# Queries, keys and features go from SBUF straight to the matmul stacks for the first chunks, and the semaphore that frees their buffer becomes another one

## The chip, the cores and the metric

One Trainium2 chip, all 8 cores, each working on one of 8 sequences with the same program; nothing passes between cores. The metric is the device time in microseconds (us) of the slowest core. "SBUF" is the on-chip memory, "PSUM banks" (A0 to E) are the 8 accumulation banks that TensorE writes. The engines are PE (TensorE), DVE (VectorE), ACT (ScalarE), POOL (GpSimd) and SP, which here only issues transfers (DMAs).

## The reference, cut to what matters

A decoder layer in three parts: attention with random features (16 heads of 16 dimensions, 24 features each), an mLSTM cross-attention, and a gated mixture of 8 experts. The change touches the first part only:

```python
qkv = (x @ Wqkv_w.T + Wqkv_b).reshape(b, l, 3, H, DH)          # x is layer-normed, l = 512
x_dash = einsum('bhld,md->bhlm', xh, proj); log_feat = x_dash - diag
q_prime = exp(log_feat - max over m) + EPS                      # k_prime: max over all keys and m
g_scores = einsum('bhmd,bhnd->bhmn', q_prime, k_prime) * SCALE + mask
l_scores = einsum('bhmd,bhnd->bhmn', q, k) * SCALE + mask
local_score = softmax(l_scores - log_norm) - where(g_scores <= 0, 0, g_scores) * g_prime_scale
out = local_score @ v + (q_prime @ cumsum(k_prime v)) * g_prime_scale
```

## The kernel before, in words

The 512 tokens of a core are 4 chunks of 128. The program has a prologue (layer norm, queries and keys, random features of all chunks), then the attention loop over chunks c = 0 to 3 with 11 steps each, then the mLSTM heads, then the experts, which fill the time from about 177 us to the end. Each engine's order is written out by hand; PSUM banks are shared by the table of groups, and engines wait on the semaphores `full_<bank>` (PE has written) and `evac_<bank>` (the reader is done).

Names that the change and the prediction touch:

- Products that need more than one pass's precision keep a high and a low part. `qk_high(t)` (ACT) and `qk_low(t)` (DVE) write them for queries and keys of chunk t into `qkhl`; `features_high(c, w)` (ACT) and `features_low(c, w)` (DVE) write them for the features of chunk c (w = 0 queries, 1 keys) into `fhl`, a single buffer (an alias of `split_2`) that every chunk reuses. So chunk c + 1 may be written only when chunk c has left it.
- The score matmuls want a "stack": for each head the partitions hold high, low, high (queries) against high, high, low (keys). `qs`, `ks` hold it for the dot products and `qfs`, `kfs` for the features (in traces all are `split`). As the heads lie along partitions in `qkhl` and `fhl`, the data takes a way over DRAM: SP stores it (`qk_dram`, `f_dram`) and loads it rearranged (`load_dots`, `load_features`), in two halves of 8 heads each.
- Semaphores: `qk_stored`, `f_stored` (a store has landed), `qs_loaded[half]`, `fs_loaded[half]` (the stack's half has landed), `fh_ready` (ACT wrote a high part).
- In the loop step s of chunk 0 PE does `scores(1, s)` (dot products of the next chunk, L1569 and L1574), `feature_scores(0, s)` (L1585), then the transposes of the probabilities (L1595) and, at steps 0, 1, 4 and 5, one chunk of the context (L1507 into bank E). Bank E is also that of the key features of chunk 1, which `features_low(1, 1)` must have read. The second half of a stack is first needed at step 4.
- DVE in a step: `maxima` (L1152), then `features_part` (L1177). DVE does `features_low(1, 0)` and `features_low(1, 1)` ahead of the first of them, after `denominator(0)` (L1145, L1147) and `scales(0)`. ACT does `features_high(1, ·)` (L827) ahead of `scores_exp(1, 0)` (L841).
- `squares(t)` (ACT, L800) feeds the sums of squares; `qk_high(t)` is L807.
- `FILLERS` are matmuls whose result is overwritten (L1496), placed by `begin(name)` ahead of the wait of their group.

Of the kernel before, what the change touches and what calls it, by code (L numbers as in the profile page):

```python
# [13 lines left out]
P = 128  # L14
# [12 lines left out]
FROWS = 3 * MP  # L27
# [214 lines left out]
FILLERS = {("x1T", 0): 5, ("s", 1, 0): 8, ("sg", 0, 0): 10, ("s", 2, 0): 8, ("sg", 1, 0): 6, ("sg", 2, 0): 6, ("sg", NT - 1, HP - 1): 6, ("pT", NT - 1, HP - 1): 8,  # L242
# [5 lines left out]
def decoder_kernel(nc, x, ctx, wqkv, bqkv, proj, wo, bo, igk, igb, fgk, fgb, onw, wg, bg, w1, b1, w2, b2, out):  # L248
    assert 4 * PCOLS == H * 2 * P and 2 * PCOLS == NT * H * MP
    qk_dram = nc.dram_tensor("qk_dram", [NT, 4, 2, P, P], F32, kind="Internal").ap()  # L250
    f_dram = nc.dram_tensor("f_dram", [NT, 2, NHALF, 2, P, NG // 2, P], F32, kind="Internal").ap()

    with ExitStack() as stack:
# [110 lines left out]
        ut = sb("ut", [P, NG, M, HG])  # L364
# [149 lines left out]
        def buffer_free(eng, e, j):  # L514

            if e >= EARLY:
                u = max(i for i, unit in enumerate(UNITS) if unit[0] == e - 2)
                eng.wait_ge(down_full, FIRST_STEP[u] + unit_steps(u))
            elif e == 0 and j < KC:
                wait_full(eng, "s", NT - 1, HP - 1)  # L520
            elif e == 0 or j < KC:
                wait_full(eng, "sg", NT - 1, HP - 1)
            else:
                for half in range(NHALF):
                    eng.wait_ge(f_stored[half], 32 * NT)
                wait_full(eng, "pv", NT - 1)
# [4 lines left out]
        def _(sp):  # L531
# [8 lines left out]
            def load_dots(c, half):  # L540

                if half == 0:
                    sp.wait_ge(qk_stored[c], 16)
                if c:
                    wait_full(sp, "s", c - 1, H // 4 * (half + 1) - 1)
                hs = slice(HP * half, HP * (half + 1))
                for dst, j, pair, single in ((qs[:, hs, :], half, 0, 2), (ks[:, c % 2, hs, :], 2 + half, 1, 0)):
                    both, high = dst[DH * pair:DH * (pair + 2), :, :], dst[DH * single:DH * (single + 1), :, :]
                    sp.dma_start(both.bitcast(F32), qk_dram[c, j, :, :, :].rearrange("s (d h) n -> (s d) (h n)", d=DH))\
                      .then_inc(qs_loaded[half], 16)  # L550
                    sp.dma_start(high.bitcast(F32), qk_dram[c, j, 0, :, :].rearrange("(d h) n -> d (h n)", d=DH))\
                      .then_inc(qs_loaded[half], 16)

            def store_features(c):
                wait_evac(sp, "kfT", c)
                for half in range(NHALF):
                    for w in range(2):
                        sp.dma_start(f_dram[c, w, half, :, :, :, :].rearrange("s p g n -> p s (g n)"),
                                     fhl[:, w, half, :, :, :].rearrange("p s g n -> p s (g n)").bitcast(F32))\
                          .then_inc(f_stored[half], 16)  # L560

            def load_features(c, half):

                sp.wait_ge(f_stored[half], 32 * (c + 1))
                if c:
                    wait_full(sp, "sg", c - 1, H // 4 * (half + 1) - 1)
                hs = slice(HP * half, HP * (half + 1))
                for w, dst, pair, single in ((0, qfs[:, hs, :], 0, 2), (1, kfs[:, c % 2, hs, :], 1, 0)):
                    both, high = dst[MP * pair:MP * (pair + 2), :, :], dst[MP * single:MP * (single + 1), :, :]
                    src = f_dram[c, w, half, :, :, :, :].rearrange("s (m h) g n -> (s m) (h g n)", m=MP)  # L570
                    sp.dma_start(both.bitcast(F32), src).then_inc(fs_loaded[half], 16)
                    sp.dma_start(high.bitcast(F32), src[0:MP, :]).then_inc(fs_loaded[half], 16)
# [16 lines left out]
            for t in range(NT):  # L589
                wait_evac(sp, "qkT", t)  # L590
                sp.dma_start(qk_dram[t, :, :, :, :].rearrange("j s p n -> p (j s) n"),
                             qkhl_of[t].rearrange("p j s n -> p (j s) n").bitcast(F32)).then_inc(qk_stored[t], 16)
                if t == 1:
                    sp.wait_ge(stacks_cleared, 2)
                    load_dots(0, 0)
                    load_dots(0, 1)
# [3 lines left out]
            store_features(0)  # L600
            load_dots(1, 0)
            load_features(0, 0)
# [173 lines left out]
        def _(act):  # L776
# [41 lines left out]
            def features_high(c, w):  # L818
# [217 lines left out]
        def _(dve):  # L1036
# [106 lines left out]
            def denominator(c):  # L1143
                wait_full(dve, "u", c)
                nc.vector.tensor_tensor(ut[:, :, :, :], by_head(bank("u", c)[:, :]), qf[:, c, :, 0:M, :], ALU.mult).then_inc(evac_of("u", c), 1)  # L1145
                wait_evac(dve, "u", c)
                nc.vector.tensor_reduce(per_head(gsum[:, :]), ut[:, :, :, :].rearrange("p g m h -> p g h m"), AX.X, ALU.add)  # L1147
# [331 lines left out]
        def _(pe):  # L1479
# [85 lines left out]
            def scores(c, u):  # L1565
                dst = begin("s", c, u)
                if u % (H // 4) == 0:
                    pe.wait_ge(qs_loaded[u // (H // 4)], 64 * (c + 1))
# [10 lines left out]
            def feature_scores(c, u):  # L1579
                dst = begin("sg", c, u)  # L1580
                if u % (H // 4) == 0:
                    pe.wait_ge(fs_loaded[u // (H // 4)], 64 * (c + 1))
# [380 lines left out]
```

## Time and profile before

| | us |
|---|---|
| median of 3 runs | 391.74 (385.52 to 391.88) |
| the profiled execution, its time | 391.6 |
| its span on the slowest core (core 5) | 389.7 |
| spans of the 8 cores | 381.6 to 389.7 |
| PE busy on core 5 | 356.4 (91%) |
| DVE, ACT, POOL busy | 228.9, 206.6, 95.6 |

The rows come from the profiled execution. The span runs from a core's first to its last instruction; the time is 1.9 us more than the span of the slowest core. "Granted clock" is TensorE's clock as a share of full speed, 1.00 for 2.4 GHz and 0.50 for 1.2 GHz.

### The profile page before, as it was taken

The page shows a single profiled execution, that of the slowest core. Times are in us where ns is not written, and L with a number is a line of the kernel's source. Part 1 is how long each engine was busy: PE and PEld are TensorE (multiplying, and loading weights), DVE is VectorE, ACT ScalarE, POOL GpSimd, SP SyncE. Part 2 cuts the span into 40 slices and gives each one's busy share as a digit, 9 for nine tenths or more (in the row PEclk, how much of TensorE's full clock was granted, in tenths as well). Part 3 has the DMA queues.
Part 4 walks back from the last instruction along what each step waited for, and adds up shares of the span by engine and source line. Part 5 has one row for each costly group of instructions (what it writes and reads, how often), then busy time and mean ns, then how long its engine had stood idle before and what let it go on. Part 6 is the DMA issues. An engine that isn't in the chain of part 4 may idle for free.

```text
span 389.7 us, 6432 instructions; the slowest of 8 cores (381.6 to 389.7 us)
## 1 busy us (share of the span) xinstructions
PE 356.4 (91%) x2355; PEld 303.0 (78%) x2355; DVE 228.9 (59%) x498; ACT 206.6 (53%) x455; POOL 95.6 (25%) x134
## 2 busy tenths in 40 slices
PE   6986769789797879988999999999999999999996
PEld 4574657676675658877999899989899898988985
DVE  5588963587676682686566445564644626464423
ACT  4535765465664434314834446765666656566432
POOL 8512832065265352753721000000000000000000
PEclk9999995969999988998999999999999999999999
DMA  6485997574579110321210001533140423300001
GB/s 137 69 190 155 206 202 174 121 183 121 145 200 240 60 56 2 102 62 54 59 51 3 2 0 56 153 118 108 57 152 11 140 77 108 109 1 2 1 2 54
DMA packets 30737, 36.42 MB, mean 93 GB/s; under 512 B 7401, under 2 KB 26097, under 8 KB 30706
## 3 DMA queue, kind: packets, MB, share of 16 engines
q1 hardware_dynamic: 29872, 34.96, 34.6%
q10 hardware_dynamic: 834, 1.05, 1.0%
q8 instruction: 19, 0.31, 0.3%
q14 instruction: 12, 0.10, 0.1%
HBM read 29.19 MB, written 6.82 MB: 92 GB/s over the span
## 4 chain that ended last, share of the span: by engine, by line
PE 68%; DVE 11%; DMA 6%; ACT 4%; SPq 4%; issue 3%; POOL 3%; POOLq 0%; DVEq 0%
PE bankA L1794 10%; PE bankB L1814 7%; PE bankB L1794 7%; PE bankC L1814 6%; PE bankC L1794 6%; PE bankE L1814 4%; PE bankD L1814 4%; DMA split<-f_dram 3%; PE bankC L1595 2%; DMA split<-qk_dram 2%; PE bankD L1705 2%; DMA f_dram<-split 2%; PE bankD L1606 1%; PE bankB L1518 1%; PE bankE L1560 1%
## 5 line engine op out<-in xcount | busy, mean ns | idle before, releaser
L1468 DVE TENSOR_TENSOR hidr<-kf,hidr 128x512 fp32r<-128x512 f32 x64 | 44.9, 701 | 86.9 <-ACT kf L1022 86.8
L759 POOL TENSOR_TENSOR E<-E,GP 128x512 f32<-128x512 f32 (+1 forms) x32 | 37.3, 1170 | 57.7 <-DVE GP L1177 57.4
L1794 PE MATMUL bankA<-qkhl,split 128*128 128x512 f32 (+1 forms) x192 | 44.0, 367 | 0.0
L1020 ACT ACTIVATE hidr<-bankA,b1p 128x512 fp32r<-128x512 f32 (+1 forms) x32 | 20.3, 635 | 37.3 <-PE bankA L1794 37.3
L992 ACT ACTIVATE GP<-bankC 128x512 f32<-128x512 f32 (+1 forms) x32 | 17.5, 546 | 33.6 <-PE bankC L1595 33.4
L1794 PEld LDWEIGHTS bankA<-qkhl,split 128*128 128x128 f32 x192 | 31.3, 189 | 4.9 <-issue 0.3
L1814 PEld LDWEIGHTS bankB<-split,hidr 128*128 128x128 f32 x240 | 32.0, 189 | 3.4 <-DVE hidr L1468 1.4
L1814 PE MATMUL bankB<-split,hidr 128*128 128x256 f32 x240 | 33.9, 282 | 0.7 <-DVE hidr L1468 0.7
L1814 PE MATMUL bankC<-split,hidr 128*128 128x256 f32 x240 | 33.9, 282 | 0.0
L1814 PEld LDWEIGHTS bankC<-split,hidr 128*128 128x128 f32 x240 | 31.0, 191 | 0.1
L1794 PE MATMUL bankB<-qkhl,split 128*128 128x256 f32 (+1 forms) x144 | 29.8, 351 | 1.1 <-DVE qkhl L1308 1.1
L1794 PE MATMUL bankC<-qkhl,split 128*128 128x256 f32 (+1 forms) x144 | 28.6, 340 | 0.0
L1020 ACT ACTIVATE hidr<-bankC,b1p 128x256 fp32r<-128x256 f32 (+1 forms) x24 | 14.0, 584 | 26.4 <-PE bankC L1794 26.4
L1177 DVE SCALAR_TENSOR_TENSOR GP<-bankB,aa,win 128x256 f32<-128x256 f32 (+1 forms) x64 | 25.4, 443 | 1.9 <-PE bankB L1585 1.9
L1794 PEld LDWEIGHTS bankB<-qkhl,split 128*128 128x128 f32 x144 | 22.5, 199 | 4.4 <-issue 2.0
L841 ACT ACTIVATE E<-bankA,nmx 128x256 f32<-128x256 f32 x48 | 22.3, 475 | 5.8 <-DVE nmx L1152 5.8
L1152 DVE TENSOR_REDUCE nmx<-bankA 128x2 f32<-128x512 f32 x24 | 16.5, 686 | 13.2 <-PE bankA L1574 12.8
L1794 PEld LDWEIGHTS bankC<-qkhl,split 128*128 128x128 f32 x144 | 21.5, 189 | 2.6 <-issue 0.3
L1020 ACT ACTIVATE hidr<-bankB,b1p 128x256 fp32r<-128x256 f32 (+1 forms) x24 | 13.9, 580 | 16.7 <-PE bankB L1794 16.7
L1814 PEld LDWEIGHTS bankD<-split,hidr 128*128 128x128 f32 x144 | 20.1, 189 | 2.6 <-DVE hidr L1468 0.6
L1595 PE MATMUL bankC<-ident,E 128*128 128x128 f32 x112 | 20.8, 308 | 1.0 <-POOL E L759 1.0
L1814 PE MATMUL bankE<-split,hidr 128*128 128x256 f32 x144 | 21.2, 283 | 0.0
(320 smaller groups left out, 740.5 us busy)
## 6 DMA issues: line engine op xcount, KB each, us to landing
wraw<-in_w SPq DMA_DIRECT2D x16, 512.0 KB, 3.8
f_dram<-split SPq DMA_DIRECT2D x16, 256.0 KB, 5.1
split<-f_dram SPq DMA_DIRECT2D x16, 256.0 KB, 4.3
qk_tm<-in_w SPq DMA_DIRECT2D x8, 512.0 KB, 3.4
wqkv_sb<-in_w SPq DMA_DIRECT2D x8, 512.0 KB, 3.9
split<-qk_dram SPq DMA_DIRECT2D x16, 128.0 KB, 3.6
split<-f_dram SPq DMA_DIRECT2D x16, 128.0 KB, 4.6
qk_dram<-qkhl SPq DMA_DIRECT2D x2, 512.0 KB, 4.5
```

What stands on the lines that cost most here:

```text
L759: nc.gpsimd.tensor_tensor(e, e, GW[:, u % 2, :, 0:slots(c), :], ALU.add).then_inc(p_ready, 1)
L841: ins = nc.scalar.activation(E2[c % 2][:, h, 0:slots(c), :], src[:, 0:slots(c), :], ACT.Exp, bias=nmx[:, h:h + 1], accum_out=sume[:, h:h + 1])
L992: nc.scalar.activation(PT[:, s % 2, :, 0:a, :], src, ACT.Copy).then_inc(evac_of("pT", c, s - 2), 1)
L1020: nc.scalar.activation(hidr[:, n % RING, 0, i * w:(i + 1) * w], bank("up", n)[:, i * w:(i + 1) * w], ACT.Relu, bias=b1p[:, e, k:k + 1])
L1152: nc.vector.tensor_reduce(nmx[:, 2 * u:2 * u + 2], src, AX.X, ALU.max, negate=True).then_inc(nmx_ready, 1)
L1177: ins = nc.vector.scalar_tensor_tensor(GW[:, u % 2, i, 0:slots(c), :], src[:, 0:slots(c), :], aa[:, h:h + 1], win[:, c % 2:c % 2 + slots(c ...
L1468: nc.vector.tensor_tensor(hidr[:, n % RING, 1, :], hid[:, n % RING, :], hidr[:, n % RING, 0, :].bitcast(F32), ALU.subtract).then_inc(hid_s ...
L1518: ins = nc.tensor.matmul(dst[:, 0:n], xT_n[:, k, t * P:(t + 1) * P], wqkv_sb[:, k, c0:c0 + n], start=k == 0, stop=k == KC - 1)
L1595: ins = nc.tensor.transpose(dst[:, o:o + P], E2[c % 2][:, 2 * u + i, k, :], ident[:, :])
L1705: ins = nc.tensor.matmul(dst[:, i * (XD + 1):(i + 1) * (XD + 1)], slot[:, c0:c0 + P], ctx_in[:, tc, h, :], start=tc == 0, stop=tc == sc)
L1794: ins = nc.tensor.matmul(dst[:, o:o + chunks * P], w1p[e % 2][w][:, c, k * P:(k + 1) * P], x3[s][:, c, tokens], start=m == 0, stop=m == le ...
L1814: ins = nc.tensor.matmul(dst, hidr[:, n % RING, s, o + t * P:o + (t + 1) * P], w2p[e % 2][w][:, k, :], start=k == 0 and m == 0 and t % 2 = ...
```

## The change

Five edits. (1) Queries and keys of chunks 0 and 1 (`c < EARLY`) are no longer stored in DRAM: `load_dots` copies each of the three stack rows from `qkhl` by a transfer of its own (16 partitions each, 64 KB), 6 to a half, where there were 4 loads. (2) The features of chunk 0 go the same way from `fhl` (96 KB each, 6 to a half), in place of 4 stores and 8 loads. (3) Only the 24 real rows of a head's 32 feature rows are stored and loaded, and the feature stack has 72 partitions instead of 96. (4) ACT does `squares(1)` after the copy of x1T 3, and `squares(3)` after `qk_high(2)`. (5) The product for the denominator is laid out with the 24 features innermost. Besides, ACT frees `fhl` for chunk 1 by a wait on `fs_loaded`, and fillers go: the 8 ahead of `s 1 0`, and 7 of the 10 ahead of `sg 0 0`.

```diff
@@ sizes and fillers
-FROWS = 3 * MP
+FROWS = 3 * M
-FILLERS = {("x1T", 0): 5, ("s", 1, 0): 8, ("sg", 0, 0): 10, ("s", 2, 0): 8,
+FILLERS = {("x1T", 0): 5, ("sg", 0, 0): 3, ("s", 2, 0): 8,
...
-        ut = sb("ut", [P, NG, M, HG])
+        ut = sb("ut", [P, NG, HG, M])
@@ load_dots
-                if half == 0:
+                if half == 0 and c >= EARLY:
                     sp.wait_ge(qk_stored[c], 16)
+                if half == 0 and c < EARLY:
+                    wait_evac(sp, "qkT", c)
...
+                if c < EARLY:
+                    for dst, j, parts_ in ((qs[:, hs, :], half, (0, 1, 0)), (ks[:, c % 2, hs, :], 2 + half, (0, 0, 1))):
+                        for r, s in enumerate(parts_):
+                            sp.dma_start(dst[DH * r:DH * (r + 1), :, :].bitcast(F32), qkhl_of[c][:, j, s, :].bitcast(F32))\
+                              .then_inc(qs_loaded[half], 16)
+                    return
@@ store_features: fhl[0:M * HG, ...] instead of fhl[:, ...]; load_features
-                sp.wait_ge(f_stored[half], 32 * (c + 1))
-                if c:
-                    wait_full(sp, "sg", c - 1, H // 4 * (half + 1) - 1)
+                if c == 0:
+                    wait_evac(sp, "kfT", 0)
+                    for w, dst, parts_ in ((0, qfs[:, hs, :], (0, 1, 0)), (1, kfs[:, 0, hs, :], (0, 0, 1))):
+                        for r, s in enumerate(parts_):
+                            sp.dma_start(dst[M * r:M * (r + 1), :, :].bitcast(F32),
+                                         fhl[0:M * HG, w, half, s, :, :].rearrange("p g n -> p (g n)").bitcast(F32))\
+                              .then_inc(fs_loaded[half], 16)
+                    return
+                sp.wait_ge(f_stored[half], 32 * c)
...
@@ SP's order
-            store_features(0)
+            load_features(0, 0)
             load_dots(1, 0)
-            load_features(0, 0)
             load_features(0, 1)
@@ features_high
-                        act.wait_ge(f_stored[half], 32 * c)
+                        if c == 1:
+                            act.wait_ge(fs_loaded[half], 96)
+                        else:
+                            act.wait_ge(f_stored[half], 32 * (c - 1))
@@ ACT's order
             copy_xT("x1T", xT_n, 2)
-            squares(1)
             qk_high(0)
             copy_xT("x1T", xT_n, 3)
+            squares(1)
...
+            qk_high(2)
             squares(3)
-            qk_high(2)
             qk_high(3)
```

How it moves rows on the engines. SP, from the transfer of the context on, to the store of the features of chunk 1; `split_0` and `split_1` are the key stacks of dots and of features, `split_2` is `fhl`. Before:

```order
L599 DMA sqt<-in_ctx 128x4x256
L558 DMA f_dram<-split_2 128x2x256 x4
L549 DMA split_0<-qk_dram 32x1024
L551 DMA split_0<-qk_dram 16x1024
L549 DMA split<-qk_dram 32x1024
L551 DMA split<-qk_dram 16x1024
L571 DMA split_1<-f_dram 64x1024
L572 DMA split_1<-f_dram 32x1024
L571 DMA split<-f_dram 64x1024
L572 DMA split<-f_dram 32x1024
```

After:

```order
L616 DMA sqt<-in_ctx 128x4x256
L577 DMA split_1<-split_2 24x4x256 x3
L577 DMA split<-split_2 24x4x256 x3
L552 DMA split_0<-qkhl 16x8x128 x3
L552 DMA split<-qkhl 16x8x128 x3
L577 DMA split_1<-split_2 24x4x256 x3
L577 DMA split<-split_2 24x4x256 x3
L552 DMA split_0<-qkhl 16x8x128 x3
L552 DMA split<-qkhl 16x8x128 x3
L566 DMA f_dram<-split_2 96x2x256 x4
```

The store of chunk 0's features is gone, the two halves of its stack are 12 transfers, one half of them ahead of the first half of chunk 1's dots and one behind it.

ACT at the end of the prologue, where it takes up the features of chunk 1 (`split_2`, banks D and E). Before:

```order
L847 ACTIVATE e<-tt 128x16 [waits t_ready]
L827 ACTIVATE split_2<-bankD 128x2x256 [waits f_stored1,f_stored0,full_D]
L827 ACTIVATE split_2<-bankE 128x2x256 [waits full_E]
L841 ACTIVATE E,sume<-bankA,nmx 128x256 [waits qk_stored3,full_B0,full_B1,qk_stored2,nmx_ready]
L841 ACTIVATE E,sume<-bankA,nmx 128x256
```

After:

```order
L866 ACTIVATE e<-tt 128x16 [waits t_ready]
L846 ACTIVATE split_2<-bankD 128x2x256 [waits fs_loaded1,fs_loaded0,full_D]
L846 ACTIVATE split_2<-bankE 128x2x256 [waits full_E]
L860 ACTIVATE E,sume<-bankA,nmx 128x256 [waits qk_stored3,full_B0,full_B1,qk_stored2,nmx_ready]
L860 ACTIVATE E,sume<-bankA,nmx 128x256
```

No row moved; the wait of the second one is now for both halves of the feature stack instead of the two stores.

PE at the start of the loop, from the transposes of chunk 1's key features. Before:

```order
L1551 MATMUL bankE<-ident,kf 128x128 x4
L1496 MATMUL bankA<-maskr,identr 128x384 x8
L1569 MATMUL bankA<-maskr,identr 128x512
L1574 MATMUL bankA<-split,split_0 128x256 x2
L1496 MATMUL bankB<-maskr,identr 128x384 x10
L1585 MATMUL bankB<-split,split_1 128x128 x2
L1507 MATMUL bankE<-ident,sqt 128x128 x2
L1569 MATMUL bankA<-maskr,identr 128x512
```

After:

```order
L1570 MATMUL bankE<-ident,kf 128x128 x4
L1588 MATMUL bankA<-maskr,identr 128x512
L1593 MATMUL bankA<-split,split_0 128x256 x2
L1515 MATMUL bankB<-maskr,identr 128x384 x3
L1604 MATMUL bankB<-split,split_1 128x128 x2
L1526 MATMUL bankE<-ident,sqt 128x128 x2
L1588 MATMUL bankA<-maskr,identr 128x512
```

15 of 18 fillers are gone; the first transpose of the context (`sqt`, bank E) stands ahead of the rest of the loop as before.

## Rows read from the trace of the kernel before

**Rows 1.** The cores: span and mean granted clock of two of the eight.

```profile
core 1: 382.6 us, clock 0.978
...
core 5: 389.7 us, clock 0.964
```

**Rows 2.** Chain that ended last, core 5, stretch 0:70: start, us, what.

```profile
50.08 7.67 DMA split<-qk_dram
```

**Rows 3.** Timeline of PE, core 5: start, us, line, [idle before it <- releaser].

```profile
21.24 0.60 PE L1526 MATMUL bankD<-ident,qk_tm 128*128 128x128 f32 x4
...
51.67 0.41 PE L1507 MATMUL bankE<-ident,sqt 128*128 128x128 f32 x2
...
52.38 0.34 PE L1585 MATMUL bankB<-split,split 96*128 96x128 f32 x2
...
57.88 0.77 PE L1569 MATMUL bankA<-maskr,identr 128*128 128x512 f32 x1 [2.34 <-DMA split<-qk_dram]
...
68.03 0.34 PE L1585 MATMUL bankB<-split,split 96*128 96x128 f32 x2
...
122.08 0.47 PE L1585 MATMUL bankB<-split,split 96*128 96x256 f32 x2 [0.97 <-DMA split<-f_dram]
```

**Rows 4.** Timeline of SP's queue, core 5: issue start, us, transfer.

```profile
38.53 2.09 SPq L558 DMA_DIRECT2D f_dram<-split  x4
...
48.09 0.57 SPq L572 DMA_DIRECT2D split<-f_dram  x1
48.70 0.42 SPq L549 DMA_DIRECT2D split<-qk_dram  x1
```

**Rows 5.** Two stretches of core 5: engines' busy time, granted clock, DMA share, GB/s.

```profile
40.00:58.00 18.00, 12.94 (x74) 10.47 (x73) 14.41 (x37) 11.78 (x46) 11.56 (x13) 0.99 1.07 205
58.00:60.00 2.00, 2.00 (x14) 1.40 (x15) 0.88 (x3) 0.00 (x0) 0.00 (x0) 0.50 1.10 244
```

**Rows 6.** Timeline of PE, core 1: steps 1, 4 and 7 of chunk 0.

```profile
53.86 0.34 PE L1585 MATMUL bankB<-split,split 96*128 96x128 f32 x2
...
57.83 0.51 PE L1569 MATMUL bankA<-maskr,identr 128*128 128x512 f32 x1 [0.81 <-ACT E L841]
...
64.91 0.34 PE L1585 MATMUL bankB<-split,split 96*128 96x128 f32 x2
```

**Rows 7.** Timeline of PE, core 3: steps 0, 1 and 7 of chunk 0.

```profile
53.90 0.44 PE L1585 MATMUL bankB<-split,split 96*128 96x128 f32 x2 [2.42 <-DMA split<-f_dram]
...
54.88 0.49 PE L1585 MATMUL bankB<-split,split 96*128 96x128 f32 x2
...
68.10 0.34 PE L1585 MATMUL bankB<-split,split 96*128 96x128 f32 x2
```

**Rows 8.** Timeline of ACT, core 5.

```profile
21.68 1.20 ACT L800 ACTIVATE sqt<-qk_tm 128x512 f32<-128x512 f32 x1 [0.75 <-DVE qk_tm L1076]
22.77 0.58 ACT L807 ACTIVATE qkhl_late<-bankD 128x512 fp32r<-128x512 f32 x1
...
47.05 0.61 ACT L827 ACTIVATE split<-bankD 128x512 fp32r<-128x512 f32 x1
47.53 0.61 ACT L827 ACTIVATE split<-bankE 128x512 fp32r<-128x512 f32 x1
```

**Rows 9.** Timeline of DVE, core 5.

```profile
23.46 0.69 DVE L1088 SCALAR_TENSOR_TENSOR qkhl_late<-bankD,qkhl_late 128x512 fp32r<-128x512 f32 x1 [0.68 <-ACT qkhl_late L807]
...
27.12 0.55 DVE L1108 TENSOR_REDUCE mk<-bankB 128x16 f32<-128x384 f32 x1
...
46.91 0.86 DVE L1147 TENSOR_REDUCE gsum<-ut 128x16 f32<-128x384 f32 x1
...
49.91 0.68 DVE L1140 TENSOR_TENSOR split<-bankE,split 128x512 fp32r<-128x512 f32 x1
```

**Rows 10.** The page's DMA issues: size of one, us to landing.

```profile
out_dram<-x SPq DMA_DIRECT2D x2, 128.0 KB, 1.8
```

**Rows 11.** Transfers of the stacks and their sources, core 5, 36 to 60 us.

```profile
DMA to landing us min/median/max: 3.2/6.3/9.8
```

More of the change, by code:

```diff
@@ L524, in buffer_free @@
                 for half in range(NHALF):
-                    eng.wait_ge(f_stored[half], 32 * NT)
+                    eng.wait_ge(f_stored[half], 32 * (NT - 1))
                 wait_full(eng, "pv", NT - 1)
@@ L558, in store_features @@
                         sp.dma_start(f_dram[c, w, half, :, :, :, :].rearrange("s p g n -> p s (g n)"),
-                                     fhl[:, w, half, :, :, :].rearrange("p s g n -> p s (g n)").bitcast(F32))\
+                                     fhl[0:M * HG, w, half, :, :, :].rearrange("p s g n -> p s (g n)").bitcast(F32))\
                           .then_inc(f_stored[half], 16)
             def load_features(c, half):
-                sp.wait_ge(f_stored[half], 32 * (c + 1))
-                if c:
-                    wait_full(sp, "sg", c - 1, H // 4 * (half + 1) - 1)
                 hs = slice(HP * half, HP * (half + 1))
+                if c == 0:
[7 more added lines that the diff above has]
+                sp.wait_ge(f_stored[half], 32 * c)
+                wait_full(sp, "sg", c - 1, H // 4 * (half + 1) - 1)
                 for w, dst, pair, single in ((0, qfs[:, hs, :], 0, 2), (1, kfs[:, c % 2, hs, :], 1, 0)):
-                    both, high = dst[MP * pair:MP * (pair + 2), :, :], dst[MP * single:MP * (single + 1), :, :]
-                    src = f_dram[c, w, half, :, :, :, :].rearrange("s (m h) g n -> (s m) (h g n)", m=MP)
+                    both, high = dst[M * pair:M * (pair + 2), :, :], dst[M * single:M * (single + 1), :, :]
+                    src = f_dram[c, w, half, :, :, :, :].rearrange("s (m h) g n -> (s m) (h g n)", m=M)
                     sp.dma_start(both.bitcast(F32), src).then_inc(fs_loaded[half], 16)
-                    sp.dma_start(high.bitcast(F32), src[0:MP, :]).then_inc(fs_loaded[half], 16)
+                    sp.dma_start(high.bitcast(F32), src[0:M, :]).then_inc(fs_loaded[half], 16)
             for t in range(NT):
@@ L589, in _ @@
             for t in range(NT):
+                if t == 0:
+                    sp.wait_ge(stacks_cleared, 2)
+                    load_dots(0, 0)
+                    load_dots(0, 1)
+                if t < EARLY:
+                    continue
                 wait_evac(sp, "qkT", t)
@@ L1144, in denominator @@
                 wait_full(dve, "u", c)
-                nc.vector.tensor_tensor(ut[:, :, :, :], by_head(bank("u", c)[:, :]), qf[:, c, :, 0:M, :], ALU.mult).then_inc(evac_of("u", c), 1)
+                nc.vector.tensor_tensor(ut[:, :, :, :].rearrange("p g h m -> p g m h"), by_head(bank("u", c)[:, :]), qf[:, c, :, 0:M, :], ALU.mult).then_inc(evac_of("u", c), 1)
                 wait_evac(dve, "u", c)
-                nc.vector.tensor_reduce(per_head(gsum[:, :]), ut[:, :, :, :].rearrange("p g m h -> p g h m"), AX.X, ALU.add)
+                nc.vector.tensor_reduce(per_head(gsum[:, :]), ut[:, :, :, :], AX.X, ALU.add)
             def maxima(c, u):
```

12 lines of the change are left out of this document (4 added, 8 removed).

## The prediction, made before the changed kernel was run

> **What bounds the kernel now.** I read four views. First the cores: core 5, the slowest, spans 389.7 us and core 1 only 382.6 us with the same program [rows 1], so some 7 us of the slowest core's time are not work. Then the chain that ended last on core 5: from 177 us on it is matmuls without gaps, which the change does not touch, so what is won ahead of that comes off the end one for one. In its first 60 us stands one long transfer, a load of the dot stack that is waited for from 50.08 us over 7.67 us [rows 2]. Then the timeline of PE: that load is the second half of chunk 1's dot stack, and step 4 of chunk 0 sits idle 2.34 us for it at 57.88 us [rows 3]. Last the stretches: from 40 to 58 us the transfer engines are full (share 1.07, at 205 GB/s), and right behind the idle time the granted clock is 0.50, that is 1.2 GHz [rows 5]. The reader is to see that the wait is a backlog: 1 MB of features is stored, 1.5 MB loaded again, and the last dots stand behind them in SP's queue, issued from 48.70 us [rows 4].
>
> The two kinds of loss differ between cores. Core 1 comes to step 4 with an idle time of 0.81 us, at ACT, and keeps its clock; from step 1 to step 7 it takes 64.91 - 53.86 = 11.05 us [rows 6]. Core 3 sits idle 2.42 us at step 0 and then needs 68.10 - 54.88 = 13.2 us [rows 7]. Core 5 needs 68.03 - 52.38 = 15.65 us, of which 2.34 are the wait: 13.3 of work [rows 3]. So the wait costs 2.3 us and the low clock behind it another 2.2.
>
> The sum is made against the profiled execution's own 391.6 us; the median of the runs, 391.74, is the same within 0.2.
>
> **ACT's order.** `qk_high(2)` starts at 22.77 us only because `squares(3)` stands ahead of it from 21.68 us on [rows 8]; its four transposes are done at 21.24 + 0.60 = 21.84 us [rows 3]. It starts there now. DVE then has its high part before it has finished its previous work, and its idle time of 0.68 us at 23.46 us goes [rows 9]. Behind it DVE works without a gap until the keys' maximum is spread, so I carry all of it on: -0.68 us, and the features of chunk 0 are ready for SP at 38.53 - 0.68 = 37.85 us [rows 4]. `squares(1)` behind two other instructions changes nothing: the constants and `qk_high(1)` follow the same three instructions. The dots of chunk 0 become 12 transfers in place of a store and 8 loads; as DVE sets the pace of this stretch and has no gap in which it waits for their scores, they are worth 0.
>
> **SP's queue and the new wait.** SP now issues 6 feature transfers, 6 of dots, 6 of features. From one issue to the next it takes 48.70 - 48.09 = 0.61 us for a feature load and some 0.46 for a load of dots (0.42 and the gap of 0.04) [rows 4]. So the last feature transfer of chunk 0 is issued at 37.85 + 6 x 0.61 + 6 x 0.46 + 5 x 0.61 = 47.3 us. The bytes till then, 12 x 96 + 6 x 64 KB = 1.5 MB, take 7.7 us at the 205 GB/s of [rows 5], less than the 9.4 us of issuing, so there is no backlog. How long a transfer from SBUF to SBUF takes to land, no row shows. The bounds are 1.8 us, for stores from SBUF on an empty queue [rows 10], and 6.3, the median in the crowded stretch, whose least is 3.2 and longest 9.8 [rows 11]. I take 3.2, the least of a stretch that is less crowded now: both halves have landed at T = 50.5 us.
>
> T matters, as ACT's `features_high(1, 0)` now waits for it, where it started at 47.05 us when the stores had landed [rows 8]. Queued behind it are the other high part, `scores_exp(1, 0)` and the context copies; DVE waits with both low parts and everything of chunk 0's steps behind them; PE waits with the context's first transpose, whose bank E the low part of the keys must free, and with all of the loop behind that. Worked out: high part at 50.5, the second 0.48 later and 0.61 long [rows 8], ends 51.6; the low part, 0.68 [rows 9], ends 52.3; PE goes on at 52.4 us. That was 51.67 [rows 3]. As DVE's first maximum now also comes later than PE's scores, I put the shift at step 1 at +0.9 us rather than 0.75: `feature_scores(0, 1)` at 52.38 + 0.9 = 53.3 us.
>
> **Fillers and the clock.** The 15 fillers removed stood in waiting time: 0. But PE has work until about 48.4 us (dots landed 47, then 0.45 of scores, 3 fillers, the first feature scores) and then nothing until 52.4: 4 us idle. Idle times of 2.34 and 2.42 us were each followed by steps at 1.2 GHz, one of 0.81 was not [rows 3, 6, 7]. So I expect the low clock in steps 1 to 4 on every core. The cover of the fillers is gone, and what it costs is that the clock loss stays although the wait it came from has moved.
>
> **Steps 1 to 7.** The last dots are issued from 47.9 to 50.7 us and land by 54 to 57; step 4 comes at 59 or later. The wait of 2.34 us is gone. With core 3's 13.2 us for these steps at the low clock [rows 7], step 7 is at 53.3 + 13.2 = 66.5 us, against 68.03 [rows 3]: -1.5 us in all, the -0.68 of ACT's order included.
>
> **24 rows and the sums.** Stores and loads of the features of chunks 1 to 3 shrink by a quarter. PE waited for one of them, 0.97 us at 122.08 us on core 5 [rows 3]; between 0 and -0.97 can go. DVE's scales for the same scores come out of the same stretch, so I take less than half, -0.4. The reduction of the denominator takes 0.86 us; one of the same size with another layout takes 0.55 [rows 9]. Four times -0.3 if the layout is the reason, 0 if the product gets slower by as much, +0.3 if it gains nothing itself. For chunk 0 ACT's wait hides it, for chunks 1 and 2 DVE is idle behind it, for chunk 3 it is inside the -0.4. Matmuls over 72 instead of 96 rows stream the same columns: 0.
>
> **Sum:** 391.6 - 1.5 - 0.4 = **389.7 us**.
>
> **Rivals.**
> - *The clock holds.* If the idle time is shorter than I think (T early, or dots late so that PE's work lies across it), the steps take core 1's 11.05 us: step 7 at 64.35, -3.7, in all 387.5 us; with T at 47.3 + 1.8 = 49.1 it is 386.1. For it speaks that core 1 had no loss here at all; against it the 4 us. Beyond that the slowest core has later low stretches, which move with any shift; core 1's span and the 1.9 us around it make 384.5, the floor of this case but for the shift.
> - *The new wait takes the place of the old one.* With a landing time of 6.3 us T is 53.6 and everything moves by 3.1: 392.8 us, slower than before. The point from which it decides is T = 52.4, a landing time of 5.1 us. With the longest landing time, 9.8 [rows 11], it is 396.3. For it speaks that every transfer is small and writes 16 or 24 partitions only, against it the smaller sum of bytes. To be slower by 2%, T would have to be 60 us, with issues of 1.1 us each in place of 0.5.
>
> The Trainium skill ("DMA: Bandwidth & Descriptors", Bandwidth) has 64 KB at 0.95 us of transfer time and 1 MB at 6.15 us, and calls transfers under 64 KB descriptor-dominated, which speaks against cutting 512 KB into pieces of 64. As an estimate by that page, the 18 transfers one behind the other take 17 us, T is 55 us and the kernel 394.2 us; its table is for another issuing engine and for DRAM as the source, and no row here shows a transfer within SBUF.
>
> **Chances.** Forecast, 388.3 to 391.3: 0.40. Clock holds or luck in the later stretches, 384.5 to 388.3: 0.25, and below it 0.13. The wait moved, 391.3 to 395.5: 0.16, and above it 0.06. The range 384.5 to 395.5 leaves out 0.19. A difference under 2%, 7.8 us, is about what a measurement of this kernel can not tell from no change (its three runs span 6.4 us). Faster by over 2%, under 383.9 us: 0.11; slower, over 399.6: 0.05; within: 0.84.
>
> **What would show it.** Right: DVE's low part of chunk 2 starts at about 22.8 us without idle time; SP starts the feature transfers at 37.9 and issues the last at 47.3; ACT's first L846 of chunk 1 waits to about 50.5, for a transfer; PE is idle for 3 to 4 us ahead of the context's transpose and at 0.5 of the clock after it; no wait at step 4. Wrong: issue times over 0.7 us, a landing time over 5, a clock of 1.00 from 52 to 60 us, or a wait of chunk 1's features, whose store now starts later.

## The result, and the profile after

The changed kernel takes 394.19 us, the median of 4 runs (394.12 to 394.49); the kernel before took 391.39 us beside it (385.52 to 391.88). The ratio is 1.0115, with a 95% interval of 1.0067 to 1.0164: slower by about 1.2%, where 0.5% less was forecast. The plain quotient of the two medians is 1.007, within that interval; the difference is under 2%, but clear of zero. Here and below, times are medians over all executions, while ratios leave out the slow ones, in which the cores of one die run at a lower clock or the time is over 1.5% above the kernel's fastest; `e_clock` and `e_best_first` were profiled in such executions (395.37 and 392.46 us). The profiled execution of the changed kernel took 394.49 us.

The cores of the changed kernel, span and mean granted clock:

```profile
core 1: 390.7 us, clock 0.956
core 2: 392.5 us, clock 0.948
...
core 4: 390.0 us, clock 0.952
core 5: 392.1 us, clock 0.948
```

All eight now lie between 390.0 and 392.5 us in this execution. Before they lay between 381.6 and 389.7: the shortest span grew by 8.4 us and the longest by 2.8. Whatever this is, it strikes every core, and most of all those that were fast. The other three executions of the changed kernel spread more, from 385.2 to 392.2 us.

SP's queue of the changed kernel, core 2 (issue start, us, transfers that stand in a row):

```profile
38.49 5.01 SPq L577 DMA_DIRECT2D split<-split  x6
43.60 3.81 SPq L552 DMA_DIRECT2D split<-qkhl  x6
47.46 4.93 SPq L577 DMA_DIRECT2D split<-split  x6
52.44 3.81 SPq L552 DMA_DIRECT2D split<-qkhl  x6
56.34 2.06 SPq L566 DMA_DIRECT2D f_dram<-split  x4
```

This answers to [rows 4]. From 38.49 us on the queue issues for 18 us without a stop; it starts on the last feature transfer at 51.62 us. The chain of the same core shows the single pieces and what hangs on the last one (start, us, what):

```profile
42.73 0.77 SPq L577
...
43.60 0.60 SPq L552
44.20 0.04 issue
...
51.62 2.60 DMA split<-split
...
54.32 0.61 ACT split L846
...
55.02 1.29 DVE split L1159 x2
```

Issuing a 96 KB transfer within SBUF takes SP 0.77 us (0.81 to 0.90 for the first two of each six) and one of 64 KB 0.60, and 0.04 us pass from one to the next. From one feature issue to the next that is 0.84 us on average. The last transfer lands 2.60 us after the start of its issue. So T, the moment at which both halves have landed, is 54.22 us.

ACT, core 2, answers to [rows 8] (timeline, as ahead of the prediction):

```profile
22.17 0.60 ACT L823 ACTIVATE qkhl_late<-bankD 128x512 fp32r<-128x512 f32 x1 [1.00 <-PE bankD L1545]
...
54.32 0.60 ACT L846 ACTIVATE split<-bankD 128x512 fp32r<-128x512 f32 x1 [7.20 <-DMA split<-split]
```

ACT waits 7.20 us for the transfer, 5.96 to 7.3 on the eight cores; before, the same instruction started at 47.05 us without a wait. DVE, core 2, answers to [rows 9]:

```profile
23.04 0.69 DVE L1107 SCALAR_TENSOR_TENSOR qkhl_late<-bankD,qkhl_late 128x512 fp32r<-128x512 f32 x1
...
46.27 0.85 DVE L1164 TENSOR_TENSOR ut<-bankA,wraw 128x384 f32<-128x384 f32 x1 [0.23 <-PE bankA L1579]
47.15 0.55 DVE L1166 TENSOR_REDUCE gsum<-ut 128x16 f32<-128x384 f32 x1
...
55.02 0.69 DVE L1159 TENSOR_TENSOR split<-bankD,split 128x512 fp32r<-128x512 f32 x1 [5.85 <-ACT split L846]
```

PE, core 2, answers to [rows 3]:

```profile
49.33 0.47 PE L1588 MATMUL bankA<-maskr,identr 128*128 128x512 f32 x1 [2.22 <-DMA split<-qkhl]
...
50.40 0.34 PE L1604 MATMUL bankB<-split,split 72*128 72x128 f32 x2
56.46 0.66 PE L1526 MATMUL bankE<-ident,sqt 128*128 128x128 f32 x2 [5.72 <-DVE split L1159]
...
57.77 0.52 PE L1604 MATMUL bankB<-split,split 72*128 72x128 f32 x2
...
62.36 0.80 PE L1588 MATMUL bankA<-maskr,identr 128*128 128x512 f32 x1
...
70.74 0.34 PE L1604 MATMUL bankB<-split,split 72*128 72x128 f32 x2
```

Step 4 (62.36 us) has no wait any more, as meant. But PE stands still 5.72 us ahead of the context's first transpose, and step 7 comes at 70.74 us, where core 5, the slowest before, had 68.03: +2.7 us, about what the kernel lost. From there to the end core 2 takes 392.5 - 70.74 = 321.8 us, core 5 before 389.7 - 68.03 = 321.7. Over all cores step 7 comes at 69.2 to 71.0 us, before at 64.1 to 68.1.

Stretches of core 2 answer to [rows 5] (PE, PEld, DVE, ACT, POOL; granted clock, DMA share, GB/s):

```profile
32.00:34.00 2.00, 2.00 (x7) 1.38 (x6) 1.45 (x5) 0.95 (x4) 1.16 (x2) 0.50 1.02 210
...
40.00:52.00 12.00, 6.72 (x35) 4.99 (x33) 8.19 (x23) 4.91 (x22) 8.62 (x9) 0.98 0.43 115
...
52.00:54.00 2.00, 0.00 (x0) 0.00 (x0) 0.00 (x0) 0.00 (x0) 0.00 (x0) 0.50 0.47 126
54.00:68.00 14.00, 11.17 (x50) 9.44 (x51) 8.45 (x20) 9.72 (x35) 3.84 (x6) 0.50 0.58 146
```

The backlog of the transfer engines is gone: share 0.43 in place of 1.07. Between 52 and 54 us no engine works at all, and the transfer engines are less than half busy: everybody waits for the last feature transfer, which SP came to only at 51.62 us. The clock is at 1.2 GHz (0.50) from 52 to 68 us.

### The profile page after: what moved, and what is told of

It reads as the page before. It is cut to its first block, busy times and chain, and to the rows that moved or that the text cites. A ratio compares the mean times of both kernels' runs of the same rounds, so it can differ in the third digit from the quotient of the medians.

```text
span 392.5 us, 6409 instructions; the slowest of 8 cores (390.0 to 392.5 us)
## 1 busy us (share of the span) xinstructions
PE 356.8 (91%) x2340; PEld 304.3 (78%) x2340; DVE 229.7 (59%) x498; ACT 206.5 (53%) x455; POOL 95.5 (24%) x134
## 4 chain that ended last, share of the span: by engine, by line
PE 72%; DVE 12%; ACT 5%; SPq 3%; issue 3%; POOL 3%; DMA 1%; POOLq 0%; DVEq 0%; ACTq 0%
PE bankA L1813 10%; PE bankB L1833 7%; PE bankC L1833 6%; PE bankC L1813 6%; PE bankB L1813 6%; PE bankE L1833 4%; PE bankD L1833 4%; PE bankC L1614 3%; SPq L577 2%; PE bankE L1579 2%; PE bankD L1625 2%; PE bankA L1588 2%; PE bankB L1604 2%; PE bankA L1593 2%; PE bankD L1724 2%
## 5 line engine op out<-in xcount | busy, mean ns | idle before, releaser
L775 POOL TENSOR_TENSOR E<-E,GP 128x512 f32<-128x512 f32 (+1 forms) x32 | 37.3, 1171 | 63.3 <-DVE GP L1196 63.1
L1813 PE MATMUL bankB<-qkhl,split 128*128 128x256 f32 (+1 forms) x144 | 28.6, 340 | 1.1 <-DVE qkhl L1327 1.1
L1813 PEld LDWEIGHTS bankB<-qkhl,split 128*128 128x128 f32 x144 | 21.5, 189 | 4.4 <-issue 2.0
L1039 ACT ACTIVATE hidr<-bankB,b1p 128x256 fp32r<-128x256 f32 (+1 forms) x24 | 13.9, 579 | 16.3 <-PE bankB L1813 16.3
```

Source lines behind the costliest of these rows:

```text
L775: nc.gpsimd.tensor_tensor(e, e, GW[:, u % 2, :, 0:slots(c), :], ALU.add).then_inc(p_ready, 1)
L1039: nc.scalar.activation(hidr[:, n % RING, 0, i * w:(i + 1) * w], bank("up", n)[:, i * w:(i + 1) * w], ACT.Relu, bias=b1p[:, e, k:k + 1])
L1813: ins = nc.tensor.matmul(dst[:, o:o + chunks * P], w1p[e % 2][w][:, c, k * P:(k + 1) * P], x3[s][:, c, tokens], start=m == 0, stop=m == le ...
```

## The experiments

Ten kernels. Ratios are to the kernel before on the same chip, with 95% intervals. The "mean span" is the average over the eight cores and over the executions that the ratio uses. It is 390.1 us for the changed kernel and 383.6 to 384.4 for the kernel before on the three chips of the experiments. Parts of a diff that only carry an edit through are left out at "...".

### e_dbl: chunk 1's features get a buffer of their own

```diff
+        fhl_1 = [b.bitcast(F32R).rearrange("p (i s g n) -> p i s g n", i=NHALF, s=2, g=NG // 2)
+                 for b in (xT[:, :, :].rearrange("p k n -> p (k n)"), x1[:, :, :].rearrange("p t d -> p (t d)"))]
+        fhl_of = [[fhl[:, w, :, :, :, :] for w in range(2)] if c != 1 else fhl_1 for c in range(NT)]
...
@@ features_high
-                if w == 0 and c:
+                if w == 0 and c >= 2:
...
```

> The changed kernel, but the high and low parts of chunk 1's features go to a buffer of their own (the arrays xT and x1, idle till then), so that ACT needn't wait for the feature stack of chunk 0. SP's order is the same. Theory W (ACT's wait for the last of 18 slowly issued transfers moves everything): ACT's feature copies start at 47 us instead of 54.3, PE goes on at 49 to 51 us instead of 56.5; the next wait is step 4 for the last 6 dots, issued by 56 us and landed at about 59, where before stood at 58.9 and the changed kernel at 63.4; the kernel takes 390 to 391.5 us, 3 to 4 less than the changed one. Rival C (what costs is that transfers within SBUF disturb PE and the other engines, or the 24-row layout): 393 to 395 us, as the changed one.

Measured: 390.30 us (before 391.23), 0.9963 [0.9922, 1.0003]. PE of core 5:

```profile
52.97 0.44 PE L1528 MATMUL bankE<-ident,sqt 128*128 128x128 f32 x2 [1.17 <-ACT cxT L876]
...
58.16 0.47 PE L1590 MATMUL bankA<-maskr,identr 128*128 128x512 f32 x1 [2.97 <-DMA split<-qkhl]
```

ACT does not wait (its high part starts at 47.12 us). The 1.5% between this kernel's ratio and the changed one's is the price of ACT's wait with all that follows it; the mean span falls from 390.1 to 385.0 us. And now the second half of the dots, issued last, is late at step 4, by 2.97 us here and by 1.36 to 3.15 us on five of the eight cores: there the wait that the change took away was only covered by the longer one in front of it.

### e_dots1_dram: chunk 1's dots over DRAM again, chunk 0's features direct

```diff
@@ load_dots
-                if c < EARLY:
+                if c < 1:
@@ the store of the dots
-                if t < EARLY:
+                if t < 1:
...
```

> The changed kernel, but the dots of chunk 1 go over DRAM as before: 4 loads of 0.46 us issue in place of 6 direct ones of 0.64 between the two halves of the features, and a store of chunk 1 at 20 us where the queue is idle. Theory W: the last feature transfer is issued 2.0 us earlier, T is 52.2 us instead of 54.2, PE goes on at 54.4: 392.2 us, 2 less than the changed kernel. If not the issue time but the landing sets T, it stays at 54 and the time at 394.

Measured: 393.69 us (before 391.23), 1.0110 [1.0080, 1.0141]. SP's queue of core 1:

```profile
38.32 5.01 SPq L577 DMA_DIRECT2D split<-split  x6
43.43 0.49 SPq L557 DMA_DIRECT2D split<-qk_dram  x1
...
45.36 4.87 SPq L577 DMA_DIRECT2D split<-split  x6
```

PE of core 1, the slowest:

```profile
54.36 0.66 PE L1526 MATMUL bankE<-ident,sqt 128*128 128x128 f32 x2 [4.87 <-DVE split L1159]
...
70.47 0.52 PE L1604 MATMUL bankB<-split,split 72*128 72x128 f32 x2
```

Four loads of 0.42 to 0.49 us stand in place of six transfers of 0.60, and PE goes on at 54.36 us, 2.1 earlier. Step 7 comes at 70.47 us all the same, 0.27 earlier: the clock stays at 1.2 GHz until about 70 us, where core 2 of the changed kernel had it back from 68 on. Cores 2 and 6 do the same; on the other five the clock is back earlier and step 7 comes at 66.6 to 68.6 us. So the earlier T, with an idle time of 4.5 to 5.3 us left, gains something on most cores (the mean span is 389.0 us against 390.1) and next to nothing on the slowest, which sets the time. The 392.2 us that were expected did not come.

### e_clock: the same waits, but PE kept busy through them

```diff
-FILLERS = {("x1T", 0): 5, ("sg", 0, 0): 3, ("s", 2, 0): 8,
+FILLERS = {("x1T", 0): 5, ("s", 1, 0): 8, ("sg", 0, 0): 3, ("s", 2, 0): 8,
...
+                            pe.wait_ge(evac["A1"], at(("s", 1, 1)) - 1)
+                            for _ in range(33):
+                                nc.tensor.matmul(banks["A1"][:, 0:3 * P], identr[:, :], maskr[:, 0:3, :].rearrange("p i n -> p (i n)"),
+                                                 start=True, stop=True)
```

> The changed kernel with PE kept busy while it waits: the 8 fillers ahead of scores(1, 0) are back and 33 more stand between feature_scores(0, 0) and the first transpose of the context. ACT's wait for the stack is left as it is, so PE goes on at 56.5 us as in the changed kernel. It separates the two parts of the loss. If the low clock that follows the idle time is a cost of its own, steps 1 to 7 take some 11.1 to 12 us instead of 13.0 and the kernel takes 392 us; if only the wait counts, or another low stretch comes later in its place, it stays at 394.

Measured: 391.82 us (before 391.90), 1.0000 [0.9965, 1.0036]. PE of core 2:

```profile
57.17 0.44 PE L1526 MATMUL bankE<-ident,sqt 128*128 128x128 f32 x2 [1.09 <-DVE split L1159]
...
69.57 0.34 PE L1604 MATMUL bankB<-split,split 72*128 72x128 f32 x2
```

Two stretches of that core:

```profile
54.00:70.00 16.00, 11.81 (x87) 9.31 (x86) 9.70 (x24) 12.05 (x43) 5.09 (x7) 1.00 0.55 136
...
76.00:120.00 44.00, 37.33 (x300) 29.09 (x299) 32.00 (x72) 27.38 (x88) 19.93 (x17) 0.96 0.55 132
```

The same stretch of core 2 of the changed kernel:

```profile
76.00:120.00 44.00, 37.96 (x269) 31.59 (x268) 28.16 (x62) 25.09 (x79) 17.94 (x16) 0.81 0.55 130
```

ACT's wait is even longer than in the changed kernel, 8.37 us against 7.20:

```profile
55.13 0.60 ACT L846 ACTIVATE split<-bankD 128x512 fp32r<-128x512 f32 x1 [8.37 <-DMA split<-split]
```

PE's real work starts 0.7 us later (57.17 against 56.46), and still the time of the slowest core is that of the kernel before. So the low clock behind the idle time is a cost of its own. On core 2, 1.2 us of it show up by step 7 (70.74 against 69.57) and 5.0 later (spans 392.5 and 386.3). From 76 to 120 us the core without the first low stretch has a clock of 0.96 and the other 0.81; that difference of 0.15 over 44 us is, as an estimate, 6.6 us of cycles, enough for it.

The fillers held the clock from 54 to 70 us on five cores. Cores 1, 5 and 6 lost it in spite of them: there step 7 comes at 71.9 to 72.7 us in place of 68.6 to 70.0, and on two of the three the clock is 0.81 from 76 to 120 us, on none of the five. The same holds over the profiled executions of all twelve kernels. Of the 31 cores with a clock of 1.00 from 54 to 70 us none was under 0.85 from 76 to 120 us. Of the 56 that were below 0.6 in one of the four 4-us slices between 54 and 70, 30 were. That is a strong link, but not a rule, and why the second low stretch comes is not shown.

The idle time is not free either. The cores that held the clock in `e_clock` reach step 7 at 68.6 to 70.0 us and end at 385.4 to 389.4; the four that held it in the kernel before (cores 1, 2, 6 and 7) reach it at 64.1 to 65.0 and end at 381.6 to 383.7. By mean spans, the kernel before on the same chip has 384.4 us, this one 387.3, the changed one 390.1: about half of the loss is the wait and half the clock. The median of the slowest core shows only the second half, because the slowest cores of the kernel before were ones that had lost the clock already.

### e_fill: only the 15 fillers back that the change removed

```diff
-FILLERS = {("x1T", 0): 5, ("sg", 0, 0): 3, ("s", 2, 0): 8,
+FILLERS = {("x1T", 0): 5, ("s", 1, 0): 8, ("sg", 0, 0): 10, ("s", 2, 0): 8,
```

> The changed kernel with the 15 fillers back that the change removed (8 ahead of chunk 1's scores, 10 in place of 3 ahead of chunk 0's second feature scores); all else as changed. My theory (what the low clock behind the 5.7 us idle time costs is the loss; 8 fillers of about 0.1 to 0.2 us cover 1 to 2 us of it and end before it does): PE is still idle about 4 us ahead of the context's transposes, the clock still falls, the time stays at 1.010 to 1.012 of the kernel before. Rival (the removed fillers were enough to hold the clock, as the kernel with 41 fillers came back to 1.000): 1.000 to 1.004, with the idle time under 3 us.

Measured: 393.90 us (393.43 to 394.36; before 390.49 there), 1.0076 [1.0052, 1.0100]; the changed kernel had 394.19. PE of core 0:

```profile
51.21 0.34 PE L1604 MATMUL bankB<-split,split 72*128 72x128 f32 x2
56.05 0.66 PE L1526 MATMUL bankE<-ident,sqt 128*128 128x128 f32 x2 [4.50 <-DVE split L1159]
```

The idle time is 4.5 us instead of 5.7, and the clock falls to 0.5 on every core. The mean span is 390.4 us, no less than that of the changed kernel. The number expected, 1.010 to 1.012, lies at the interval's edge, but the absolute time is that of the changed kernel; "fillers removed: 0" holds.

### e_feat_dram: chunk 0's features over DRAM (24 rows), the dots direct

```diff
@@ SP's order
-            load_features(0, 0)
+            store_features(0)
             load_dots(1, 0)
+            load_features(0, 0)
             load_features(0, 1)
@@ features_high
-                        if c == 1:
-                            act.wait_ge(fs_loaded[half], 96)
-                        else:
-                            act.wait_ge(f_stored[half], 32 * (c - 1))
+                        act.wait_ge(f_stored[half], 32 * c)
...
```

> The changed kernel, but the features of chunk 0 go over DRAM as before (in 24 rows), with ACT's wait on the stores; the dots of chunks 0 and 1 stay direct. Theory W: the stores land by 46.5 us and ACT goes on at 47, so nothing of the 5.7 us idle time at step 0 stays; 12 direct transfers of dots take 12 x 0.64 us to issue in place of 8 x 0.46, so the last dots land at 56 to 58 us and step 4 waits 0 to 2 us: 389.5 to 391.5 us. Rival D (the direct dots are what costs): 393 us or more.

Measured: 392.41 us (before 391.23), 0.9997 [0.9950, 1.0044]; mean span 384.6 us. ACT takes up chunk 1's features at 47.11 us, without a wait. PE of core 0 then waits twice, for the loads; the first wait, 2.1 to 3.7 us over the eight cores, had not been expected:

```profile
51.20 0.44 PE L1595 MATMUL bankB<-split,split 72*128 72x128 f32 x2 [2.64 <-DMA split<-f_dram]
...
57.53 0.47 PE L1579 MATMUL bankA<-maskr,identr 128*128 128x512 f32 x1 [1.40 <-DMA split<-qkhl]
```

SP's queue of that core has the price list in one place:

```profile
38.59 2.20 SPq L566 DMA_DIRECT2D f_dram<-split  x4
40.89 3.77 SPq L552 DMA_DIRECT2D split<-qkhl  x6
...
45.33 0.39 SPq L580 DMA_DIRECT2D split<-f_dram  x1
45.77 0.34 SPq L579 DMA_DIRECT2D split<-f_dram  x1
```

Four stores and eight loads take SP 2.20 + 3.5 = 5.7 us to issue; the 12 direct transfers took 5.01 + 4.93 = 9.9. The direct copies hold the queue longer than the way over DRAM, though they move 1.15 MB (12 x 96 KB) in place of 1.9. The rival, that the direct dots are what costs (393 us or more), did not come: with them kept and the direct features gone, the loss is gone.

### e_act_order: the kernel before with ACT's order alone

```diff
-            squares(1)
             qk_high(0)
             copy_xT("x1T", xT_n, 3)
+            squares(1)
...
-            squares(3)
             qk_high(2)
+            squares(3)
```

> The kernel before with ACT's new order alone. By the prediction the features of chunk 0 are ready 0.68 us earlier: 390.7 us against 391.4 of before. Rival K (the gain is taken back by a low clock from 31 to 37 us, as the changed kernel's cores 0, 2, 3, 5, 6 show, whose SP starts at 38.5 and not at 37.1): SP's first feature transfer stays at 38.5 us on those cores, 391.4 us.

Measured: 390.56 us (before 391.23), 0.9991 [0.9950, 1.0032]. SP starts the features' store at 38.49 us on core 2, and the clock there is low from 31 to 37 us:

```profile
32.00:34.00 2.00, 2.00 (x7) 1.38 (x6) 1.46 (x5) 0.95 (x4) 1.15 (x2) 0.50 1.19 155
```

Over the eight cores SP starts at 37.9 us on average, 0.7 earlier than before, as forecast; but in the time of the slowest core there is no gain that can be told from zero.

### e_rows24: the kernel before with 24 rows and ACT's order

```diff
-FROWS = 3 * MP
+FROWS = 3 * M
@@ store_features and load_features
-                                     fhl[:, w, half, :, :, :]
+                                     fhl[0:M * HG, w, half, :, :, :]
...
-                    src = f_dram[c, w, half, :, :, :, :].rearrange("s (m h) g n -> (s m) (h g n)", m=MP)
+                    src = f_dram[c, w, half, :, :, :, :].rearrange("s (m h) g n -> (s m) (h g n)", m=M)
```

> The kernel before with the 24-row stores and loads and ACT's order, nothing direct. A quarter less to store and load of the features: the last dots of chunk 1 land 1.5 to 2 us earlier than 57.75, so the wait of 2.34 us at step 4 shrinks to under 1 us and the low clock behind it comes on fewer cores: 388.5 to 390 us. If the bytes are not what delays the dots (but SP's queue or the order), 391.

Measured: 389.11 us (before 391.90), 0.9942 [0.9894, 0.9989]. PE of core 2 at step 4:

```profile
56.74 0.47 PE L1569 MATMUL bankA<-maskr,identr 128*128 128x512 f32 x1 [1.54 <-DMA split<-qk_dram]
```

This is the wait of [rows 3], but 1.54 us on one core is no gain: over the eight cores it is up to 2.30 us here and was up to 2.34 before. The slowest core here, core 7 with 388.8 us, waits 3.14 us at step 0, for features:

```profile
54.04 0.44 PE L1585 MATMUL bankB<-split,split 72*128 72x128 f32 x2 [3.14 <-DMA split<-f_dram]
```

So the expectation that the wait shrinks to under 1 us with a quarter of the feature bytes gone was missed. The time is 0.6% less, the interval reaches to 0.1%, and where that gain comes from is not shown.

### e_ut: the kernel before with the sums by head alone

```diff
-        ut = sb("ut", [P, NG, M, HG])
+        ut = sb("ut", [P, NG, HG, M])
...
```

> The kernel before with the sums laid out by head alone: the product is written into rows by head, the sum then reads neighbours. From the trace of the changed kernel: product 0.85 us in place of 0.56, reduction 0.55 in place of 0.86, so the pair costs the same to 0.02 us and the time is 1.000 (0.996 to 1.004) of the kernel before. Rival (the last wait of a chunk is for the denominator, so a later start of the reduction delays something behind the product): product and reduction as said, but over 1.005.

Measured: 390.14 us (before 390.49), 0.9997 [0.9958, 1.0036]. DVE of core 2:

```profile
47.04 0.84 DVE L1145 TENSOR_TENSOR ut<-bankA,wraw 128x384 f32<-128x384 f32 x1 [0.23 <-PE bankA L1560]
47.92 0.55 DVE L1147 TENSOR_REDUCE gsum<-ut 128x16 f32<-128x384 f32 x1
```

The stride moved from the reading side of the sum, 0.86 us [rows 9], to the writing side of the product; the same product in the kernel before, written without it, takes 0.56 us. Together nothing.

### e_best and e_best_first: both waits away

`e_best` joins the buffer of `e_dbl` and the dots of `e_dots1_dram`. `e_best_first` adds:

```diff
-            load_features(0, 0)
             load_dots(1, 0)
+            load_features(0, 0)
...
-FILLERS = {("x1T", 0): 5, ("sg", 0, 0): 3, ("s", 2, 0): 8,
+FILLERS = {("x1T", 0): 5, ("s", 1, 0): 8, ("sg", 0, 0): 3, ("s", 2, 0): 8,
```

> Chunk 1's features in a buffer of their own and the dots of chunk 1 over DRAM, features of chunk 0 direct. SP: features 38.5 to 43.4, 4 loads to 45.3, features to 50.2, 4 loads to 52.2, landed by 55. Step 0 goes at 49.5 us (bound by DVE's scales and low parts), step 4 at 55 with no wait or under 0.5 us: 3 us less than the buffer alone, which waited 2.97 us there: 387 to 388 us. If the clock takes the gain back, as it did where the dots of chunk 1 alone went over DRAM (PE 2.1 us earlier, time 0.5 us less), it is 390.

Measured: 389.61 us (before 391.90), 0.9969 [0.9934, 1.0005]; mean span 383.3 us. The 387 to 388 us did not come. No core waits more than 0.5 us for the dots at step 4, but on cores 2, 3, 6 and 7 the clock is 0.50 from 54 to 58 us behind several idle times of 0.6 to 1.4 us, and the two slowest cores, 6 and 7, are among them.

> As the one before, with the first half of chunk 1's dots ahead of the features in SP's queue and the 8 fillers ahead of scores(1, 0) back, so that PE has neither an idle time at 47 us nor one at step 4: 386.5 to 388 us.

Measured: 389.01 us (384.70 the lowest), 0.9908 [0.9865, 0.9951], mean span 381.4 us: faster than both kernels. PE and two stretches of its core 2:

```profile
55.86 0.50 PE L1590 MATMUL bankA<-maskr,identr 128*128 128x512 f32 x1 [0.79 <-ACT E L862]
```

```profile
48.00:62.00 14.00, 10.31 (x78) 8.28 (x77) 10.60 (x27) 10.24 (x39) 5.65 (x9) 1.00 0.80 184
62.00:76.00 14.00, 10.54 (x74) 8.12 (x73) 8.09 (x21) 7.08 (x24) 2.94 (x4) 0.97 0.50 119
```

No idle time over 1.2 us from 44 us to step 7, which stands at 62.9 to 63.1 us on seven cores (61.6 on the eighth), the clock stays up until then, and seven cores end between 379.9 and 381.6 us. One, core 3 with 390.5, has a clock of 0.80 from 120 to 170 us. The time is the slowest core's, so it falls by 0.9% only. Against `e_best` two things changed, the order and the fillers, and no run separates them.

## Why the prediction was wrong

The forecast was 389.7 us, the median 394.2; the likeliest case, forecast with 0.40, did not come, but the rival "the new wait takes the place of the old one" (0.16). **The step that failed is the issue time of SP's queue**: "0.61 us for a feature load and some 0.46 for a load of dots", taken from loads out of DRAM and carried over to copies within SBUF. It measured 0.84 and 0.64. Step by step:

- **ACT's order, -0.68.** `qk_high(2)` starts at 22.17 us, at once behind its transposes, and DVE's idle time is gone, as said. SP's first issue, over the eight cores, moved from 37.7 to 39.4 us (mean 38.6) to 37.0 to 38.6 (mean 38.0): the right size on average. But forecast was 37.85, and on the five cores that lose the clock at 31 to 37 us it is 38.25 to 38.63, on the other three 37.03 to 37.23. The prediction had no such low stretch; before, it was on three cores. Over all profiled executions here it (a mean clock under 0.8 from 30 to 38 us) was on 8 of 16 cores with the old order of ACT and on 61 of 80 with the new one, which suggests a link and does not show one.
- **SP's queue, last issue at 47.3 us.** Measured 51.62. Of the 4.3 us, 0.6 is the later start, 3.7 the issue time: the 17 issues ahead of the last take 13.1 us in place of 9.5. The range for T was argued from the landing time alone; the issue time got one value and no bounds, though no row of before showed a transfer within SBUF. The list of signs did name it ("issue times over 0.7 us").
- **Landing, 3.2 us taken, 1.8 to 6.3 as bounds.** Measured 2.60. With it T is 54.22 where 50.5 was forecast, beyond the point of decision, 52.4.
- **Behind T.** The high and low parts took 0.5 and 0.7 us each, as worked out; from T to the transpose 2.24 us (1.9), from there to step 1 another 1.31 (0.9). PE goes on at 56.46 instead of 52.4.
- **The clock.** Forecast low on every core behind 4 us idle; it came, behind 5.7 us, from 52 to 68 us. Its price was put at 2.2 us by step 7; in `e_clock`, the cores that lost it take 13.5 to 13.6 us from step 1 to step 7 and those that held it 11.6 to 11.7: 1.9 us. That seven of the eight cores have a clock of 0.81 again between 76 and 120 us was not in the sum. It did not need to be: core 5, on which the sum was made, had later low stretches of its own (0.92 from 76 to 120 us, 0.94 from 120 to 177). That this balanced is luck.
- **Steps 1 to 7: 13.2 us.** Measured 70.74 - 57.77 = 13.0. No wait at step 4: right, though `e_dbl` shows that it is right only because everything before came late.
- **24 rows and the sums.** PE has no wait for feature loads of a later chunk: the -0.97 of [rows 3] is gone. But `e_act_order`, with all 32 rows, has no such wait on any core either, and before only core 5 had it. From step 7 on the times are the same (321.8 against 321.7 us), at different clocks, so two cores can't tell whether the -0.4 was there; `e_rows24` has 0.6% and not its cause. The sums are worth 0, as the second of the three cases had it.

With the measured start, issue and landing times the prediction's own working gives T = 54.2 and step 7 at 54.2 + 1.9 + 0.9 + 13.2 = 70.2 us, +2.2 against 68.03, and 393.8 us less at most 0.4. The way in which T decides was the rival's: the new wait takes the place of the old one. But the rival reached its late T by a landing time of 5.1 us or more, and the landing took 2.60; the issue time brought it there. So that the measured time lies in the rival's range is in part luck. The forecast of a difference under 2% (0.84) came.

The estimate by the Trainium skill ("DMA: Bandwidth & Descriptors", Bandwidth), 0.95 us for each of the 18 transfers one behind the other, gave T = 55 and 394.2 us, and came closest. That is luck, as it hit for another reason: the transfers do not follow one another (share 0.43, each lands in 2.6 us), it is the issues that do. The same page ("Issuing engines are not separate DMA queues") says that initiating a transfer usually costs a sequencer little against the transfer itself. Here that does not hold for a row of small ones: 0.77 us of issuing stand in the 2.60 to landing, and 18 issues follow one another for 13.9 us before the last of them is under way (38.49 to 52.4). For the landing of one, the page's fit (Anatomy of one DMA: 2.0 us fixed and the bytes over 436 GB/s, made for another issuing engine) gives 2.2 us as an estimate for 96 KB, against the measured 2.60.

What is open: why three cores of `e_clock` and core 3 of `e_best_first` lose the clock, why a first low stretch is so often followed by a second, and whether ACT's order makes the low stretch at 31 to 37 us likelier. The direct copies were not tried on a second issuing engine, which would test the queue by itself.

## What to carry to other kernels

Price a transfer on the queue that issues it as well as on the engines that carry it, for its own kind: cutting a load into more and smaller direct copies can save 40% of the bytes and still hold the queue 1.7 times as long, while the transfer engines stand half idle. When a buffer's release moves from the end of a store to the end of a load, look at what is queued behind the engine that waits, and give the next user another buffer if there is one. An idle time of 4 to 6 us of PE costs here about as much again in the clock that follows; making it 1 us shorter gave the slowest core next to nothing, and filling it with matmuls gave the slowest core's time back. And look at all cores beside the slowest: the metric hid half of this loss, as its slowest core had already lost the clock before.

## What the runs showed of the hardware

- SP's issue time by kind: SBUF to SBUF 0.77 us (96 KB, 24 rows, 96 source partitions; 0.81 to 0.90 for the first two of six) and 0.60 (64 KB, 16 rows); loads of dots from DRAM 0.42 to 0.49 (`e_dots1_dram`); feature loads from DRAM in 24-row form mostly 0.34 and 0.39, four stores in 2.2 us (`e_feat_dram`). The direct feature transfers were dearer to issue than those loads by a factor of two, the direct dots by 20% or more.
- Transfers within SBUF landed 2.4 to 3.5 us after their issue (median 2.6) at a share of 0.43.
- With a wait of over 4 us in front of a low clock on every core, the times of a kernel's executions lie close together: within 0.4 us for the changed kernel (4 executions), 1.1 for `e_dots1_dram` (10). The kernel before spreads over 6.4 us in 4.
- A core with a clock of 1.00 from 54 to 70 us never had one of 0.81 from 76 to 120 (31 cores); of those that fell below 0.6, over half did (30 of 56).
- DVE, 384 elements: strided write 0.85 us, plain 0.56; strided read in a reduction 0.86, plain 0.55.
